# Attention and gated-MLP layer on 8 cores: half of the transposes by DMA, and two groups' queries and keys in the prologue

### What does this kernel compute?

```python
# x (8, 4096, 1024) float32; 16 heads of 64; blocks of 64 tokens
qkv = x @ W_qkv.T + b_qkv
q, k, v = jnp.split(qkv, 3, axis=-1)
q = q * 64 ** -0.5
# qb, kb, vb: (b, head, block, 64, 64)
attn = jax.nn.softmax(jnp.einsum('bhnld,bhnmd->bhnlm', qb, kb), axis=-1)
out = jnp.einsum('bhnlm,bhnmd->bhnld', attn, vb)      # back to (b, t, e)
x = layernorm(x + out @ W_out.T + b_out)
gate = x @ (w_gate / 127).T                           # 3072 x 1024, int32
up = x @ (w_up / 127).T
x = layernorm(x + (silu(gate) * up) @ (w_down / 127).T)
```

### What does the change do?

Four things are altered. For groups a >= 4 (`TDMA`) the transposes of the probabilities and of x1 are DMAs with transpose, issued by SyncE, straight from SBUF to SBUF. The queries and keys of group 1 are computed in the prologue, beside the attention of group 0, with their input loaded early into `x1T`, their weights in `hT` and `wd`, and six of their eight results in `x1`; group 1's scores still run in the slots of group 0. From group 1 on, queries and keys come one slot earlier, and scores share a slot with the products with V; `pT` has two buffers. The bf16 copy of the query and key weights is stored at group 3 and not at group 2, and SyncE issues a copy's store three tiles later in its program.

```diff
+TDMA = 4
 def qk_slot(c):
+    return 2 * c + 2
+def s_slot(c):
     return 2 * c + 3
...
-def soft_slot(c):
-    return 2 * c + 5
+def soft_slot(c):
+    return 2 * c + 4
...
     if kind == "qk":
-        return 2
+        return 3
...
-        pT = sb("pT", 1024)
+        pT = sb("pT", 2 * 1024)
...
         def qk_first(c):
-            return wd[:, c * 2048:(c + 1) * 2048]
+            if c < 6:
+                return hT[:, c * 2048:(c + 1) * 2048]
+            return wd[:, (c + 4) * 2048:(c + 5) * 2048]
...
+            def transpose_x1(a):
+                if a > 0:
+                    sq.wait_ge(p_u, MCH * a)
+                for l in range(4):
+                    g = 4 * a + l
+                    sq.wait_ge(v_nb, g + 1)
+                    sq.dma_start(out=x1T[:].rearrange("p (k j) -> p k j", j=512)[:, :, l * 128:(l + 1) * 128],
+                                 in_=x1b[:, (g % 2) * E:(g % 2 + 1) * E], transpose=True).then_inc(d_xt[g % 2], 16)
+
+            def transpose_p(a, c):
+                n = NU * a + c
+                o = (n % 2) * 1024
+                if n >= 2:
+                    sq.wait_ge(p_o, n - 1)
+                sq.wait_ge(v_p, 2 * n + 2)
+                sq.dma_start(out=pT[:, o:o + 1024].rearrange("p (q m) -> p q m", m=128),
+                             in_=pm[:, o:o + 1024], transpose=True).then_inc(d_pt[n % 2], 16)
...
+            for i, tile in enumerate(TILES):
+                before = TILES[i - RING] if i >= RING else None
+                step = before if before and before[0] == "gu" else None
+                if step and step[2] == 0 and step[1] >= TDMA:
+                    transpose_x1(step[1])
+                if i >= 3 and is_kept(TILES[i - 3]):
+                    keep(TILES[i - 3])
+                if not is_cast(tile):
+                    load(tile)
+                c = unit_at(soft_slot, step[2]) if step else None
+                if c is not None and TDMA <= step[1] + 1 < NS:
+                    transpose_p(step[1] + 1, c)
...
             load_halves(wv, wv_in, 1, d_wv)
+            load_xT(1)
             for c in range(2, NU):
                 load_qk(c)
...
-            load_xT(1)
-            load_cast(("gu", 0, 0))
-            load_cast(("gu", 0, 1))
+            for j in range(RING):
+                load_cast(("gu", 0, j))
+            for q in range(5):
+                load_wd(q)
...
                 c = unit_at(qk_slot, j)
-                if c is not None:
+                if c is not None and a > 1:
                     queries_keys(a, c)
...
                 c = unit_at(t_slot, j)
-                if c is not None:
+                if c is not None and a < TDMA:
                     transposes(a, c)
...
-            for c in range(2, NU):
+            queries_keys(0, 2)
+            transposes(0, 0)
+            scores(0, 2)
+            for c in range(3, NU):
                 queries_keys(0, c)
+                attend(0, c - 3)
+                queries_keys(1, c - 3)
                 transposes(0, c - 2)
                 scores(0, c)
-                attend(0, c - 2)
-            for c in range(NU - 2, NU):
-                transposes(0, c)
+            for c in range(NU - 3, NU):
+                queries_keys(1, c)
                 attend(0, c)
+                if c + 1 < NU:
+                    transposes(0, c + 1)
...
                 down(s, 0)
-                if more:
+                if a < TDMA:
                     x1_transposes(a, 0)
```

More of the change, by code:

```diff
@@ L29 @@
 LNEPS = 1e-5
+TDMA = 4
 def qk_slot(c):
+    return 2 * c + 2
+def s_slot(c):
     return 2 * c + 3
-def s_slot(c):
+def soft_slot(c):
     return 2 * c + 4
-def soft_slot(c):
-    return 2 * c + 5
 def t_slot(c):
@@ L102 @@
         KEPT[_t] = _n[_key]
-_A = [("q", 0, 0), ("q", 0, 1)] + [("v", 0, l) for l in range(4)] + [("q", 0, c) for c in range(2, NU)]
-_A += [("w", 0, l) for l in range(4)]
+_A = [("q", 0, 0), ("q", 0, 1)] + [("v", 0, l) for l in range(4)] + [("q", 0, 2)]
+for _c in range(3, NU):
+    _A += [("q", 0, _c), ("q", 1, _c - 3)]
+_A += [("q", 1, _c) for _c in range(NU - 3, NU)] + [("w", 0, l) for l in range(4)]
 for _a in range(1, NS):
-    _A += [("v", _a, l) for l in range(4)] + [("q", _a, c) for c in range(NU)] + [("w", _a, l) for l in range(4)]
+    _A += [("v", _a, 0), ("v", _a, 1), ("v", _a, 2)]
+    if _a > 1:
+        _A += [("q", _a, 0)]
+    _A += [("v", _a, 3)]
+    if _a > 1:
+        _A += [("q", _a, c) for c in range(1, NU)]
+    _A += [("w", _a, l) for l in range(4)]
 BEFORE = {t: u for u, t in zip(_A, _A[1:])}
+QK_NO = {(t[1], t[2]): i + 1 for i, t in enumerate([t for t in _A if t[0] == "q"])}
 def build_nc():
@@ L181, in build_nc @@
         d_qk = [sem("d_qk%d" % i) for i in range(NU)]
+        d_xT0 = sem("d_xT0")
         d_x = [sem("d_x%d" % i) for i in range(4)]
+        d_xt = [sem("d_xt%d" % i) for i in range(2)]
+        d_pt = [sem("d_pt%d" % i) for i in range(2)]
         d_y = [sem("d_y%d" % i) for i in range(4)]
@@ L209, in qk_first, with qk_of, wait_pT, wait_pm_read @@
         def qk_first(c):
-            return wd[:, c * 2048:(c + 1) * 2048]
+            if c < 6:
+                return hT[:, c * 2048:(c + 1) * 2048]
+            return wd[:, (c + 4) * 2048:(c + 5) * 2048]
+        def qk_of(a, c):
+            if a == 1 and c < 6:
+                return x1[:, 4 * E:7 * E].bitcast(BF16)[:, c * 1024:(c + 1) * 1024]
+            o = ((NU * a + c) % 3) * 1024
+            return qk[:, o:o + 1024]
+        def wait_pT(e, n):
+            if n < NU * TDMA:
+                e.wait_ge(a_t, n + 1)
+            else:
+                e.wait_ge(d_pt[n % 2], 16 * ((n - NU * TDMA) // 2 + 1))
+        def wait_pm_read(e, n):
+            if n < NU * TDMA:
+                e.wait_ge(p_t, n + 1)
+            else:
+                e.wait_ge(d_pt[n % 2], 16 * ((n - NU * TDMA) // 2 + 1))
+        def wait_x1b_read(e, g):
+            if g < 4 * TDMA:
+                e.wait_ge(p_xt, g + 1)
+            else:
+                e.wait_ge(d_xt[g % 2], 16 * ((g - 4 * TDMA) // 2 + 1))
+        def x_of(a):
+            return x1T if a == 0 else xT
         def stream_group(tile):
@@ L240, in _ @@
                 sq.dma_start(out=dst[:], in_=src).then_inc(d_const, 16)
-            for tile in TILES:
+            def transpose_x1(a):
[6 more added lines that the diff above has]
+                                 in_=x1b[:, (g % 2) * E:(g % 2 + 1) * E], transpose=True).then_inc(d_xt[g % 2], 16)
@@ new lines, in transpose_p, with keep @@
+            def transpose_p(a, c):
[6 more added lines that the diff above has]
+                             in_=pm[:, o:o + 1024], transpose=True).then_inc(d_pt[n % 2], 16)
+            def keep(tile):
+                kept = wqk_s if tile[0] == "qk" else wgu_s
+                sq.wait_ge(d_cast[slot(tile)], LANDED[tile])
+                sq.dma_start(out=kept[tile[2]], in_=ring_of(tile)).then_inc(d_keep[slot(tile)], 16)
@@ L242, in _, with load @@
+            def load(tile):
                 kind, s, c = tile
-                kept = wqk_s if kind == "qk" else wgu_s
                 at = keep_at(kind, c)
[L245 to L253, removed]
+                if s == at + 1:
+                    first = (kind, at, c)
+                    sq.wait_ge(d_keep[slot(first)], KEPT[first])
+                wait_slot_free(sq, tile)
+                sq.dma_start(out=ring_of(tile),
+                             in_=(wqk_s if kind == "qk" else wgu_s)[c]).then_inc(d_load[slot(tile)], 16)
@@ L267, in load_xT @@
             def load_xT(a):
-                if a > 0:
+                if a > 1:
                     g.wait_ge(p_k, NU * a)
                     g.wait_ge(p_v, 8 * a)
-                g.dma_start(out=xT[:], in_=xT_in[a]).then_inc(d_xT, 16)
+                g.dma_start(out=x_of(a)[:], in_=xT_in[a]).then_inc(d_xT if a > 0 else d_xT0, 16)
             def load_x(gt):
+                if 4 <= gt < NX1:
+                    g.wait_ge(p_s, NU + 2 * (gt - 4) + 2)
                 if gt >= NX1:
@@ L312, in load_wd @@
             def load_wd(q):
-                if q < NU:
-                    g.wait_ge(p_k, NU + q + 1)
+                if q >= 10:
+                    g.wait_ge(p_k, QK_NO[1, q - 4])
                 g.dma_start(out=wd[:, q * 2048:(q + 1) * 2048],
@@ L334, in _ @@
                 add_bias(l)
-            for j in range(2, RING):
-                load_cast(("gu", 0, j))
-            for q in range(NU, MCH // 2):
+            for q in range(5, MCH // 2):
                 load_wd(q)
@@ L342, in _ @@
                 load_cast(("gu", 0, j))
[L343 to L347, removed]
+            for l in range(3):
+                load_x(4 + l)
             for s in range(NS):
@@ L400, in wait_banks @@
                 elif kind == "q":
-                    tn.wait_ge((a_q, a_k)[half], NU * a + i + 1)
+                    tn.wait_ge((a_q, a_k)[half], QK_NO[a, i])
                 else:
@@ L405, in values @@
             def values(a, l):
```

(80 more changed lines are left out.)

### What did one profiled run look like?

One profiled execution on the slowest core, in us unless ns is written; L12 is line 12 of the kernel. 1 busy time (PEld: TensorE's weight loads), 2 busy tenths in 40 slices (PEclk: granted clock), 3 DMA queues, 4 the chain that ended last, 5 costly groups with the idle time before them and its releaser, 6 DMA issues.

```text
span 1642.0 us, 24085 instructions; the slowest of 8 cores (1619.3 to 1642.0 us)
## 1 busy us (share of the span) xinstructions
PE 1573.6 (96%) x8448; PEld 724.7 (44%) x8448; DVE 838.5 (51%) x1314; ACT 422.2 (26%) x609; POOL 217.2 (13%) x317
## 2 busy tenths in 40 slices
PE   4869999999799999999999999999999999999997
PEld 1434444444344444444444444444444444444443
DVE  1662566526555267543664446643665536644433
ACT  1412342023330233202440134302342024411110
POOL 2040113211202001022001210022000220002001
PEclk9867899999999999999999999999999999999999
DMA  9782799339933375414451243513444144312411
GB/s 156 140 139 42 145 172 190 109 81 212 231 87 122 89 211 162 116 52 143 141 156 64 89 143 129 154 52 104 143 137 119 52 141 141 129 65 83 150 63 52
DMA packets 57124, 201.35 MB, mean 123 GB/s; under 512 B 6192, under 2 KB 10288, under 8 KB 55984
## 3 DMA queue, kind: packets, MB, share of 16 engines
q0 software_dynamic: 25472, 85.99, 26.2%
q1 hardware_dynamic: 31536, 113.83, 20.7%
HBM read 218.67 MB, written 33.55 MB: 154 GB/s over the span
## 4 chain that ended last, share of the span: by engine, by line
PE 90%; DMA 6%; issue 1%; DVE 1%; ACT 1%; POOL 0%; POOLq 0%; SPq 0%; DVEq 0%; ACTq 0%
PE ps_f L529 39%; PE ps_f L545 20%; PE ps_a L433 12%; PE ps_a L413 7%; PE ps_a L487 7%; DMA ring<-wqk 3%; PE ps_t L463 2%; DMA wv_s<-wv 2%; DMA wqk_s<-ring 1%; PE ps_t L473 1%; PE ps_s L450 1%; PE ps_s L502 1%; DMA ring<-wgu_s 1%; DVE pm L760 0%; ACT pT L649 0%
## 5 line engine op out<-in xcount | busy, mean ns | idle before, releaser
L529 PE MATMUL ps_f<-x1T,ring 128*128 128x512 bf16 x3072 | 702.1, 384 | 12.3 <-DMA ring<-wgu_s 6.1
L529 PEld LDWEIGHTS ps_f<-x1T,ring 128*128 128x128 bf16 x3072 | 298.7, 99 | 368.9 <-issue 43.7
L545 PE MATMUL ps_f<-wd_s,hT 128*128 128x512 bf16 x1536 | 336.2, 379 | 1.0 <-DVE hT L780 1.0
L770 DVE SCALAR_TENSOR_TENSOR th<-th,ps_f 128x512 f32<-128x512 f32 x192 | 132.0, 687 | 394.3 <-ACT th L675 392.3
L545 PEld LDWEIGHTS ps_f<-wd_s,hT 128*128 128x128 bf16 x1536 | 149.4, 98 | 177.5 <-issue 1.5
L675 ACT ACTIVATE th<-ps_f 128x512 f32<-128x512 f32 x192 | 114.7, 597 | 307.3 <-PE ps_f L529 307.3
L433 PE MATMUL ps_a<-xT_s,ring 128*128 128x512 bf16 x768 | 173.9, 379 | 0.5 <-DMA ring<-wqk 0.4
L780 DVE TENSOR_TENSOR hT<-th,ps_f 128x512 bf16<-128x512 f32 x192 | 131.9, 687 | 61.5 <-PE ps_f L529 58.2
L827 DVE SCALAR_TENSOR_TENSOR x<-ps_f,x 128x512 f32<-128x512 f32 x64 | 44.2, 691 | 190.2 <-PE ps_f L545 190.2
L664 ACT ACTIVATE x1T<-ps_s 128x1024 bf16<-128x1024 bf16 x32 | 32.5, 1024 | 361.4 <-PE ps_s L502 361.2
L413 PE MATMUL ps_a<-wv_s,xT_s 128*128 128x512 bf16 x512 | 120.6, 393 | 4.6 <-DMA wv_s<-wv 4.6
(11 more groups left out here) (44 smaller groups left out, 811.0 us busy)
## 6 DMA issues: line engine op xcount, KB each, us to landing
ring<-wgu_s SPq DMA_DIRECT2D x144, 512.0 KB, 3.9
ring<-wgu POOLq DMA_DIRECT2D x48, 512.0 KB, 8.5
ring<-wqk_s SPq DMA_DIRECT2D x40, 512.0 KB, 3.6
x<-x POOLq DMA_DIRECT2D x32, 512.0 KB, 7.2
y<-x POOLq DMA_DIRECT2D x32, 512.0 KB, 3.1
wgu_s<-ring SPq DMA_DIRECT2D x24, 512.0 KB, 8.8
xT_s<-xT POOLq DMA_DIRECT2D x8, 1024.0 KB, 11.0
wd_s<-wd POOLq DMA_DIRECT2D x12, 512.0 KB, 11.0
```

Source lines behind the costliest of these rows:

```text
L529: i = tn.matmul(ps_f[:, b:b + 512], w[:, wi * 1024 + k * 128:wi * 1024 + (k + 1) * 128], x1T[:, k * 512:(k + 1) * 512], start=(k == 0), st ...
L545: i = tn.matmul(ps_f[:, b:b + 512], hT[:, m * 512 + l * 128:m * 512 + (l + 1) * 128], wd[:, m * E + half * 512:m * E + (half + 1) * 512], ...
L770: v.scalar_tensor_tensor(t, t, 1.0, ps_f[:, b:b + 512], ALU.add, ALU.mult).then_inc(v_st, 1)
```

### How fast was the old version?

| | |
|---|---|
| time, median of 3 runs | 1631.35 us (1630.64 to 1790.71) |
| profiled execution, its own time | 1643.69 us |
| its span on the slowest core | 1642.0 us (cores 1619.3 to 1642.0) |
| TensorE busy | 1573.6 us, 96% of the span |
| VectorE, ScalarE, GpSimd busy | 838.5, 422.2, 217.2 us |
| granted TensorE clock, mean of cores | 0.971 to 0.989 |
| share of the chain that ended last | TensorE 90%, DMA 6% |

### Faster or slower?

Faster: a run takes 3.9% less time than it did.

The changed kernel takes 1566.99 us (median, 1566.4 to 1567.54), the kernel before 1630.99 us: a ratio of 0.9609, interval 0.9591 to 0.9628, so 64 us or 3.9% faster. Measured again on another chip the ratio was 0.9616 (0.9603 to 0.963). The forecast was 1591 us, 1570 to 1620.

The account below looks back on a forecast made before the run. TensorE was taken to bound the kernel, with next to no idle time in the late groups. The sum was 1631 - 30 + 4 - 15 - 6 + 7, or 1591 us, range 1570 to 1620.

Parts of the forecast that it names:

- the three sources: Late groups' transposes off TensorE, -30 +4 us; group 1's queries and keys in the prologue, -15; stores at group 3, -6 +7.
- The net for the transposes: Groups 4 to 7: probabilities and x1 transposes leave TensorE, about 30 us gained, less 4 us of new waits.
- new waits at the group boundaries: From the last down product to the next group: 4 us allowed, as x1's last DMA transposes start late.
- The copy through ScalarE: At the last group's end, where nothing covers x1's last transposes: the existing copy costs about 2 us.
- my way to a slower kernel: DMA transposes well over 10 us hold up ring loads in SyncE's queue: about 1670 us; slower by over 2%: 0.08.
- the second: Prologue and group 0's slots: group 1's queries and keys move into TensorE's idle time, for a gain of 15 us.
- the clock of 0.75 there: Prologue, 50 to 150 us: TensorE's granted clock of 0.75 may stay as it is.
- the growth of the prologue: Prologue: grows by less than the 28 to 30 us leaving group 0's slots, since TensorE idles 14.2 and 4.8 us.
- The third step: Group 1's slots, 400 to 600 us: moving stores to group 3 gives back about 6 us; casts may cost 7.
- my fear that the cost would come back elsewhere: Casts in group 3 and group 0's shorter slots, still fed by casting DMAs, may cost 7 us.
- the two terms of the prologue and the ring: Moved queries and keys gain 15 us; stores moved to group 3 give back about 6, against 7 for casts.
- the clock stays low: Prologue: the granted clock of 0.75 may stay as it is, beside a gain of 15 us.

Follow-up runs that it names:

- run 27: Not a run label: in "lets these additions run 27 us earlier", "run" is a verb, for GpSimd's output bias additions coming 27 us earlier.

### Why was the prediction wrong?

The direction was right and each of the three sources gave time, but the sum fell 24 us short: I forecast 40 us less, 64 were measured. The main cause of the outcome is two parts of like size. With the prologue's part undone alone the kernel took 30 us more (ratio 0.9795 against 0.9609), with the transposes put back on TensorE alone 26 us more (0.9771). With the stores of the query and key weights put back alone it took 8 us more, not sure by its interval. That these add up to 64 us is partly luck, because the three kernels ran on a chip where the changed kernel didn't. The cores of the die there without the many short falls to 0.81 put the three at 29, 23 and 4 us (the 29 with up to 3 us of one stretch at 0.81). In group 1's slots the new order of the slots and stores gives some 4 us more, from few cores: with the stores back at group 2 the mean of these cores was 143.6 us there, against 147.8 us in the kernel before. That makes about 60 us, and so is the difference between like cores: 1624.4 us in the mean of the four that were never at 0.81 before, 1564.0 after.

- The net for the transposes came out, by two errors that cancel. I had 30 us off TensorE and 4 us of new waits at the group boundaries, 26 net. Measured by the time it was 26, by the lengths of the stages in the traces 23.3, with no new wait. The 30 us were TensorE's busy time, and that counts more than the time a transpose holds up the next product. In the kernel before, the eight transposes of a unit are recorded as 0.62 us, but the next product starts 0.46 us after them:
```profile
1357.93 0.62 PE L463 MATMUL ps_t<-ident_s,pm 128*128 128x128 bf16 x8
1358.39 3.62 PE L529 MATMUL ps_f<-x1T,ring 128*128 128x512 bf16 x16
```
  Eight units a group are 3.7 us, and the stages gave back 3.6. (The copy through ScalarE that I put at about 2 us is 1.03 us in its row.) The new waits didn't come: a DMA transpose lands 3.1 us after its issue in the median, and the last down stage with x1 transposes is 48.5 us, where its own products are 12 x 3.45 + 2 x 3.45 = 48.3. The DMA of 256 KB that holds up the queue for over 10 us, my way to a slower kernel, isn't there.
- The step that failed is the second: that group 1's queries and keys in the prologue gain 15 us, and that the clock of 0.75 there may stay as it is. It was worth 29 to 30 us when undone alone, and 25.7 us by the stages against core 1 of before. The 28 to 30 us leaving group 0's slots stood in the sum at about their size (27.6 us at full clock), but the growth of the prologue was taken as 13 to 15 us. It was 8.1 us against core 1 of before and 5.5 us against its slowest core. And group 0's slots shrank by more than the work that left them, 33.8 and 42.3 us. What I left out is that the moved work fills the idle time that had brought the clock down. Before, the granted clock fell to 0.5, 1.2 GHz, for 17 to 21 us in the prologue on every core, while TensorE waited for the last units' softmax (9.5 us at once on core 1). Group 0's slots ran at 0.99 on the best cores, 0.97 on core 1 and 0.90 on the slowest, which was also granted only 0.81 for part of them. In the changed kernel the clock is 1.00 from 50 us until the last 10 us. I saw the low clock in the windows and wrote it down as a fact of the stretch, not as a consequence of the idle time there.
- How much of it is the clock: with matmuls that do nothing useful in the same idle time of the kernel before, the clock stayed up and the kernel was 7 us faster (0.9958). The two traces say the same of the change itself: from 30 us to the end of group 0's slots TensorE of core 1 was busy 212.1 us before and 205.1 us after, for the same products, so 7.0 us are the clock's. The other 20.5 us of that stretch are idle time that is gone (33.9 to 13.4 us). I had read 19 us of idle time between 50 and 150 us on the slowest core. That core ran at 0.81 there, so that its work took longer and left less idle time; core 1 idled 26.7 us in the same 100 us.
- A part of the idle time may have gone for a reason that I didn't name. TensorE's longest wait in the prologue from 30 us on, 9.5 us on the cores never at 0.81, was for one write of VectorE, which took 10 us in place of 0.7 while GpSimd added the output bias. The change also lets these additions run 27 us earlier, and the longest wait for such a write is now 1.8 us. That the two engines slow each other is seen in these rows side by side; a kernel with the additions moved and nothing else wasn't tried, so how the 20.5 us divide between filled time and the shorter wait stays open.
- The third step was sized too low as well: 6 us gained in group 1's slots and 7 us lost elsewhere. Measured: 11.8 us gained there, 0.4 gained in group 2's slots, and nothing lost to the casts in group 0's shorter slots, where TensorE waits for no ring tile. With the stores put back at group 2, group 1's slots grew from 137.8 to between 139.0 and 148.4 us. The same edit alone in the kernel before gave 2 us (0.9987): group 1's slots fell to 138.4 and group 2's rose to between 141.0 and 151.8. So my fear that the cost would come back elsewhere was right for the old order, and the new order mostly prevents it. It isn't the prologue or the DMA transposes that do: with either undone, group 2's slots stayed at 137.8 to 139.5 us on cores 0 to 3. What is left is the slots one earlier or the stores issued three tiles later by SyncE; which of the two wasn't tried.
- The range of 1570 to 1620 ended 3 us above the result. It was too narrow on the low side, since the two terms of the prologue and the ring were both set low, by 15 and some 9 to 13 us.

### What carries over to other kernels?

When idle time on TensorE lies under a low granted clock, work moved into it can gain twice: it takes time that was idle, and it keeps the clock up. Here 7 of 27.5 us were the clock's. Count the moved work at the full clock on both sides and let the stretch behind speed up too. A term "the clock stays low" should be asked what the engine did before the clock fell, and each long wait what the other engines did during it. Read idle time on a core that stands for the median run, not on one that happened to be slow. Busy time of short matmuls overstates what taking them off gives back; the start of the next product tells it. A store moved to another stage took its wait with it here, until the order around it changed too.

### What did the runs show of the hardware?

- A DMA transpose from SBUF to SBUF of 256 KB took 3.0 to 3.1 us from issue to landing, beside ring loads of 512 KB; the slowest of 48 took 8.2 us. By the median that is 262,144 bytes in 3.1 us, 85 GB/s, latency included. The Trainium skill, page "DMA: Bandwidth & Descriptors", section "Latency and other measured facts", gives a DMA transpose with a non-contiguous middle dimension an effective 261 GB/s. By that figure alone the estimate would be 1.0 us; the trace's duration from issue is three times as long, and it is what a kernel has to cover.
- The DMA packets of the slowest core rose from 57124 to 107810, nearly all of the increase under 512 B (6192 to 56880), and the hardware queue's share of the 16 engines only from 20.7% to 25.5%. The loads of the query and key weights took 4.6 us in place of 3.6, by the medians.
- Besides 0.5 and 1.00 the records have stretches at 0.81, between the two levels. In the kernel before four of eight cores were granted it between about 42 and 204 us, with breaks at 0.5. The Trainium skill, page "TensorE: Matmul & The Clock Gate", section "Seeing it yourself", tells of a limiter that takes a whole die to 13/16. The trace differs: in that run cores 2 and 3 of one die and 4 and 5 of the other showed 0.81, and their neighbours on the same dies did not. The changed kernel's cores showed none of it in its first run, with TensorE busier than before, and 4.7 us on two cores in its second.
- VectorE wrote half of a unit's probabilities (64x512, bf16) in 0.69 us in the median and in 9.95 us at the longest, in the prologue of the kernel before on core 1. The long one lies under four additions of GpSimd (128x1024, float32, 9.2 us together), and the same pairing took up to 2.3 us for one write in the changed kernel.
